# A four-layer graph network: candidate bias in one product behind the gate products, and x3 - n on GpSimd, in the last pass

## The diff under test

Three things in node_gru. The bias of the candidate is widened once to both halves (bias2), and one product of 2 x 256 columns puts it into pN. On TensorE the gate products of both halves now come first, signalled by g0 and g1, then this bias and the candidate's products of both halves, signalled by a new step gn, for which VectorE's q waits; the wait for q of the item two before moves down to the candidate's part, and the gate products wait for rz1 of that item. And d = x3 - n moves from VectorE to GpSimd, where it is the first step of the turn, ahead of the gathers and of e and r.

```diff
--- before.py
+++ after.py
@@ -2153,11 +2153,13 @@
         slots = range(RING)
         x3_in, out_done = ([sm(f"{n}{s}", c) for s in slots] for n in ("x3_in", "out_done"))
         row_in = g["node_in"]
+        widened = sm("hn_bias_widened", c)
+        bias2 = sb("o_bias2", [P, 2, D], BF16, c)
         rows4 = g["E4"]
-        V = Steps(sm("node_vec", c), "rz0:5 d:6 rz1:5 w:6 nm:7 v:6 q:5 st:6 q2:5 ag:6")
-        O = Steps(sm("node_pool", c), "e:7 r:7")
+        V = Steps(sm("node_vec", c), "rz0:5 rz1:5 w:6 nm:7 v:6 q:5 st:6 q2:5 ag:6")
+        O = Steps(sm("node_pool", c), "d:6 e:7 r:7")
         A = Steps(sm("node_act", c), "n:6 x3T:3 out:8 th:5 pf:0")
-        M = Steps(sm("node_mat", c), "t:3 g0:4 g1:4")
+        M = Steps(sm("node_mat", c), "t:3 g0:4 g1:4 gn:4")
 
         t = {n: [sb(f"o_{n}{s}", [P, 2, D], F32, c) for s in range(places)]
              for places, names in ((4, ("v", "out")), (2, ("x3T", "q", "n", "d"))) for n in names}
@@ -2206,6 +2208,8 @@
 
         @block.vector
         def _(dve):
+            nc.vector.tensor_copy(bias2[:, :, :], g["bias_hn"][:, :].unsqueeze(1).to_broadcast([P, 2, D])).then_inc(widened, 1)
+
             def gate(i, j):
 
                 R, G = size(i)
@@ -2220,15 +2224,12 @@
             def turn(now):
                 if i := now.back(5):
                     gate(i, 0)
-                if i := now.back(6):
-                    dve.wait_ge(*A.at(i, "n"))
-                    nc.vector.tensor_tensor(part("d", i), part("x3", i), part("n", i), ALU.subtract).then_inc(V.sem, 1)
                 if i := now.back(5):
                     gate(i, 1)
                 if i := now.back(6):
 
                     R, G = size(i)
-                    dve.wait_ge(*V.at(i, "d"))
+                    dve.wait_ge(*O.at(i, "d"))
                     nc.vector.scalar_tensor_tensor(part("d", i), rz[i.slot % 2][0:R, 0:G, D:2 * D], -1.0, part("d", i),
                                                    ALU.add, ALU.mult).then_inc(V.sem, 1)
                 if i := now.back(7):
@@ -2246,6 +2247,7 @@
 
                     R, G = size(i)
                     dve.wait_ge(*A.at(i, "th"))
+                    dve.wait_ge(*M.at(i, "gn"))
                     nc.vector.scalar_tensor_tensor(part("q", i), rz[i.slot % 2][0:R, 0:G, 0:D], 1.0,
                                                    pN[i.slot % 2][0:R, 0:G, :], ALU.add, ALU.mult).then_inc(V.sem, 1)
                 if i := now.back(6):
@@ -2272,6 +2274,11 @@
         @block.gpsimd
         def _(pool):
             def turn(now):
+                if i := now.back(6):
+                    pool.wait_ge(*A.at(i, "n"))
+                    if old := i.back(2):
+                        pool.wait_ge(*V.at(old, "v"))
+                    nc.gpsimd.tensor_tensor(part("d", i), part("x3", i), part("n", i), ALU.subtract).then_inc(O.sem, 1)
                 if i := now.back(2):
 
                     R, G = size(i)
@@ -2334,6 +2341,8 @@
 
         @block.tensor
         def _(pe):
+            pe.wait_ge(widened, 1)
+
             def lhs(i, j, k):
                 R, G = size(i)
                 o = (j * KC + k) * R
@@ -2358,22 +2367,25 @@
                     pe.wait_ge(*A.at(i, "x3T"))
                     if old := i.back(2):
 
-                        pe.wait_ge(*V.at(old, "q"))
+                        pe.wait_ge(*V.at(old, "rz1"))
                     for j in range(2):
                         if j < G:
                             for k in range(KC):
-                                nc.tensor.matmul(pRZ[2 * s + j][0:R, :], lhs(i, j, k), g["whhT"][:, k, 0:2 * D],
-                                                 start=(k == 0), stop=(k == KC - 1))
-                            nc.tensor.matmul(pN[s][0:R, j, :], g["ones_b"][:, 0:R], g["bias_hn"][:, :],
-                                             start=True, stop=False)
-                            for k in range(KC):
-                                last = nc.tensor.matmul(pN[s][0:R, j, :], lhs(i, j, k), g["whhT"][:, k, 2 * D:3 * D],
-                                                        start=False, stop=(k == KC - 1))
+                                last = nc.tensor.matmul(pRZ[2 * s + j][0:R, :], lhs(i, j, k), g["whhT"][:, k, 0:2 * D],
+                                                        start=(k == 0), stop=(k == KC - 1))
                         else:
 
                             last = nc.tensor.matmul(pRZ[2 * s + j][0:R, 0:1], g["ones_b"][:, 0:R],
                                                     g["bias_hn"][:, 0:1], start=True, stop=True)
                         last.then_inc(M.sem, 1)
+                    if old := i.back(2):
+                        pe.wait_ge(*V.at(old, "q"))
+                    nc.tensor.matmul(pN[s][0:R, 0:G, :], g["ones_b"][:, 0:R], bias2[:, 0:G, :], start=True, stop=False)
+                    for j in range(G):
+                        for k in range(KC):
+                            last = nc.tensor.matmul(pN[s][0:R, j, :], lhs(i, j, k), g["whhT"][:, k, 2 * D:3 * D],
+                                                    start=False, stop=(j == G - 1 and k == KC - 1))
+                    last.then_inc(M.sem, 1)
             turns.run(pe, turn)
 
 
```

## The computation

```python
def _gru_cell(x, h, w_ih, w_hh, b_ih, b_hh):
    gi = x @ w_ih.T + b_ih
    gh = h @ w_hh.T + b_hh
    i_r, i_z, i_n = jnp.split(gi, 3, axis=-1)
    h_r, h_z, h_n = jnp.split(gh, 3, axis=-1)
    r = jax.nn.sigmoid(i_r + h_r)
    z = jax.nn.sigmoid(i_z + h_z)
    n = jnp.tanh(i_n + r * h_n)
    return (1.0 - z) * n + z * h
...
msg = h[edge_src] + relvectors[edge_rel]
red = jax.ops.segment_sum(msg, edge_dst, num_segments=h.shape[0])
return _gru_cell(red, h, w_ih, w_hh, b_ih, b_hh)
...
x = _layernorm(x + _L3_gnn_ref(x, ...), axis=-1)
```

## The kernel as it stood

| | us |
|---|---|
| median of 3 executions | 4693.48 |
| lowest, highest | 4687.99, 4711.31 |
| the profiled execution | 4741.08 |
| its span | 4739.0 |

### One profiled run, no edit

How to read it: one execution, slowest core, us unless ns; L and a number is a source line. 1 busy time by engine, 2 the same in 40 slices (tenths; PEclk the granted TensorE clock), 3 DMA queues, 4 the chain that set the end, 5 groups by cost and what they waited for, 6 DMA issues and landing times. The chain is left out here.

```text
span 4739.0 us, 87438 instructions
## 1 busy us (share of the span) xinstructions
PE 4064.3 (86%) x18429; PEld 2761.6 (58%) x18429; DVE 3747.8 (79%) x12241; ACT 2964.9 (63%) x7184; POOL 2621.1 (55%) x3468
## 2 busy tenths in 40 slices
PE   5888888598888777777468887999998999999998
PEld 4667777476656555555234444666665555555554
DVE  5888999697666557777688875777776999999998
ACT  3989999797777567787434443000006777777776
POOL 5766777476444344443265552766654555555554
PEclk9999999898999889999589998999999999999999
DMA  5999777576999646666477774888874555555554
GB/s 134 241 243 248 268 270 266 188 209 194 284 285 280 205 120 194 183 185 183 127 208 218 215 211 129 241 239 239 238 223 146 162 162 161 162 160 162 162 160 123
DMA packets 767526, 951.08 MB, mean 201 GB/s; under 512 B 142535, under 2 KB 558358, under 8 KB 767228
## 3 DMA queue, kind: packets, MB, share of 16 engines
q1 hardware_dynamic: 641020, 710.70, 49.3%
q0 software_dynamic: 126208, 237.32, 19.1%
HBM read 632.97 MB, written 438.68 MB: 226 GB/s over the span
## 5 line engine op out<-in xcount | busy, mean ns | idle before, releaser
L2365 PE MATMUL o_pRZ<-whhT,o_x3T 128*128 128x512 f32 x1564 | 737.3, 594 | 0.0
L2330 ACT ACTIVATE o_xg<-gi_bias 128x1536 f32<-128x1536 f32 x196 | 287.6, 1468 | 627.8 <-PEq L188 627.8
L665 ACT ACTIVATE d_x<-d_v,d_nm,d_rs 128x256 f32<-128x256 f32 x1173 | 619.5, 708 | 26.1 <-DVE d_nm L533 26.1
L2282 POOL DMA_INDIRECT o_xg<-E,node_i x391 | 491.4, 1257 | 149.5 <-issue 110.9
L2370 PE MATMUL o_pN<-whhT,o_x3T 128*128 128x256 f32 x1564 | 402.7, 380 | 0.0
L743 PE MATMUL d_pH<-W1x,d_x1T 128*128 128x256 f32 x1564 | 399.5, 385 | 0.0
L2365 PEld LDWEIGHTS o_pRZ<-whhT,o_x3T 128*128 128x128 f32 x1564 | 282.6, 191 | 197.5 <-issue 187.5
L2140 PE MATMUL gi_pRZ<-wihT,gi_aT 128*128 128x512 f32 x792 | 374.2, 595 | 0.0
L2370 PEld LDWEIGHTS o_pN<-whhT,o_x3T 128*128 128x128 f32 x1564 | 267.1, 191 | 150.0 <-issue 129.9
L1014 POOL DMA_INDIRECT sum_Xd<-in_x,dst_i x198 | 187.4, 946 | 234.0 <-DVE efeat L1110 138.5
L743 PEld LDWEIGHTS d_pH<-W1x,d_x1T 128*128 128x128 f32 x1564 | 272.4, 194 | 46.0 <-issue 1.4
(11 more groups left out here) (389 smaller groups left out, 11781.7 us busy)
## 6 DMA issues: line engine op xcount, KB each, us to landing
X<-d_x SPq DMA_DIRECT2D x585, 256.0 KB, 2.4
E<-gi_gi SPq DMA_DIRECT2D x198, 384.0 KB, 3.6
d_x<-in_x SPq DMA_DIRECT2D x195, 256.0 KB
o_xg<-X SPq DMA_DIRECT2D x195, 256.0 KB, 4.8
out<-o_out SPq DMA_DIRECT2D x195, 256.0 KB, 3.0
MSG<-n_msg SPq DMA_DIRECT2D x198, 128.0 KB, 2.7
sum_m<-MSG SPq DMA_DIRECT2D x198, 128.0 KB
X<-sum_x SPq DMA_DIRECT2D x198, 128.0 KB
```

What stands on the lines that cost most here:

```text
L665: last = nc.scalar.activation(place(into, i)[0:R, j, :], place(frm, i)[0:R, j, :], ACT.Identity, bias=nm[s][0:R, k, n, j:j + 1], scale=rs[ ...
L2282: nc.gpsimd.indirect_dma_start(out=xg[i.slot][0:R, j, :], out_offset=None, in_=rows4[:, :], in_offset=bass.IndirectOffsetOnAxis(ap=g["node ...
L2330: nc.scalar.activation(xg[i.slot][0:R, 0:G, D:4 * D], g["gi_bias"][0:R, :].unsqueeze(1).to_broadcast([R, G, 3 * D]), ACT.Copy)\
L2365: nc.tensor.matmul(pRZ[2 * s + j][0:R, :], lhs(i, j, k), g["whhT"][:, k, 0:2 * D], start=(k == 0), stop=(k == KC - 1))
```

## Measured

The kernel now needs 12.2% more time.

The changed kernel takes 5275.42 us (median of 4, 5257.65 to 5286.68) against 4702.4 us before (median of 4, 4687.99 to 4713.17): ratio 1.1217, 95% interval 1.1169 to 1.1266. It is 573 us slower. The profiled execution took 5286.68 us.

A forecast was written before the change was run, and what follows sets the result against it. The prediction took a ring through GpSimd, VectorE and ScalarE to bound the changed last pass: 9.0 us a turn against TensorE's 5.82, over some 195 turns 620 us, added to 4693 for 5310 us, range 5200 to 5430.

The forecast's parts named there:

- TensorE bounds the pass before: Last pass before the change: TensorE's matmuls busy all 200 us at 2.4 GHz, a turn of 5.82 us.
- The one wide bias product: TensorE in the last pass: 2 x 256 columns stream as many as two of 256; turn stays near 5.8 us.
- VectorE's saving of 0.69 us: VectorE in the last pass: loses one operation of 0.69 us, worth little since VectorE isn't the bound.
- The rival of the forecast: GpSimd's order closes no ring, r being ready before nm; 5.82 us a turn, 4690 us; within half a per cent 0.03.
- The ring: Last pass: q2, n, d, both gathers, e, r, nm and back to q2 in sequence; sum 9.1 us, taken as 9.0.
- d on GpSimd: Part of the last pass's ring: estimated at 1.3 us, somewhat under twice VectorE's 0.69.
- gathers, e and r: GpSimd's part of the last pass's ring: e, r and both gathers, 4.04 us from the timeline before.
- nm to q2's end: VectorE's part of the last pass's ring: 3.31 us less a wait of 0.48 that falls away, 2.83.
- handovers: Waits between engines in the last pass's ring: three, 0.3 us together.
- the allowance of some tenths: Second gather on GpSimd, 1.47 us, may come down by some tenths with VectorE idle; ring taken as 9.0 us.
- 3.2 us over 195 turns: Last pass: the ring's 9.0 us against 5.82 a turn, over some 195 turns, adds 620 us.
- TensorE idles a third of each turn: TensorE in the last pass: its clock could fall, but 5.8 us stretched by half would stay under the ring.

## Looking back

### Why the forecast of a much slower kernel was right, and where its sum was off

The main cause, stated outright: putting d = x3 - n, which waits for n, ahead of the two gathers and of e and r (the reciprocal root) in GpSimd's in-order program closed a ring through GpSimd, VectorE and ScalarE of 8.8 us a turn, where the turn had been TensorE's 5.8 us. The changed kernel took 573 us more than the kernel before. On the chip of the further runs, where the kernel before took 4727.05 us, d moved ahead of the gathers and nothing else changed gave 5300.32 us (one execution), again 573 more. With d still on GpSimd but behind the gathers it was 4786.24 us, 59 more; with d behind e and r as well, 4741.94 us, 15 more, or 0.3%.

The claims of the forecast, one by one:

1. *TensorE bounds the pass before, at 5.82 us a turn.* Right. It was busy for all of 200 us at the full clock (1.00, that is 2.4 GHz).
2. *The one wide bias product is worth nothing, since it streams the same columns, and TensorE's turn stays.* Right, as far as the runs can tell. With TensorE's part of the change alone the time was 4725.38 us against 4727.05, ratio 1.0006 (0.9978 to 1.0035); the wide product takes 0.22 us of TensorE's chain, each narrow one took 0.11.
3. *VectorE's saving of 0.69 us is worth nothing, as VectorE isn't the bound.* Nothing contradicts it: with d as GpSimd's last step VectorE's busy time fell from 182 to 157 us in 200, and the turn was 5.88 us, not shorter; but that turn still held a ring over GpSimd's d, so it proves little. What d's leaving VectorE would give with no cost on GpSimd was not measured.
4. *A ring closes over q2, n, d, the gathers, e, r, nm and q2.* Right, and shown: the kernel after has VectorE waiting 642.4 us at nm for rs, GpSimd 685.9 us at d for n, and ScalarE 851.5 us at n for q2, where VectorE's nm had no wait before. The rival of the forecast, that r is ready before VectorE reaches nm and TensorE's turn of 5.82 us stays, is thereby out.
5. *The ring is 9.1 us by its parts, taken as 9.0.* Its parts were nearly right, the sum 0.2 to 0.3 us too long. Forecast and measured, in us:

| part | forecast | measured |
|---|---|---|
| q2's end to n's end | 0.67 | 0.66 |
| d on GpSimd | 1.3 | 1.27 |
| gathers, e and r, with the gaps between them | 4.04 | 4.05 |
| nm to q2's end | 2.83 | 2.73 |
| handovers (n to d, r to nm) | 0.3 | 0.11 |
| sum | 9.1 | 8.8 |

The handovers were the term that was most mis-sized, 0.11 us and not 0.3: a wait that ends costs 0.03 to 0.08 us in this trace, not 0.1, and I counted three where the gap between d and the gathers already lay in the 4.05. The path from nm to q2's end took 0.10 us less than forecast. And that the 4.04 for the gathers, e and r fitted is in part luck: the second gather did come down with VectorE idle, from 1.47 us to 0.99, but the first, which had been 1.09, went up to 1.54, with VectorE's w (the product of d with a gate) now beside it. The pair stayed at 2.5 us, so the allowance of some tenths for VectorE being idle gained nothing.

6. *3.2 us over 195 turns, 620 us, and so 5310.* Measured 8.75 - 5.82 = 2.93 us an item over the whole pass, times 195 = 571 us, against 573 between the medians. The forecast took the ring for 0.25 us a turn too long, which makes 49 us. That it lay only 35 us above the measured 5275.42 is for the rest due to its start, 4693 us, which is 9 us under the 4702.4 that the kernel before has with one more execution, and to rounding.
7. *TensorE idles a third of each turn, and its clock could fall at no cost.* Right in kind. TensorE was idle for 50 of 200 us, a quarter and not a third, as part of its work ran slower: over the 200 us from 4400 the granted clock was 0.92, where it had been 1.00 before the change. One fall in the kernel after (length, busy PE, PEld, DVE, ACT, POOL, clock, DMA):

```profile
4406.00:4411.70 5.70, 5.55 (x12) 2.50 (x13) 3.60 (x9) 4.08 (x6) 2.91 (x3) 0.70 0.30 92
4411.70:4415.30 3.60, 2.15 (x10) 1.52 (x8) 1.60 (x4) 0.33 (x1) 1.83 (x3) 1.00 0.43 109
```

Behind 2.30 us in which TensorE was idle the mean was 0.70, partly at 1.2 and partly at 2.4 GHz, and the eight gate products took 5.29 us; behind 1.50 us idle, a turn later, the clock stayed at 1.00, and they took 3.60. From nm to nm (4404.85, 4413.67, 4422.48 us) both turns lasted 8.8 us, the one at a mean clock of 0.81 and the next at 1.00: the ring's parts run on other engines. The forecast's reason was thinner than that: its 5.8 us stretched by half is 8.7, only 0.1 us under the measured ring, and it gave no reason for the half.

How much of the loss is the gathers and how much d: moving d behind the gathers took the turn from 8.75 to 6.10 us, 2.65 us (in the middle of the pass from 8.82 to 6.09, 2.73). In the kernel after the two gathers with their gaps reach from 4409.59 (d's end) to 4412.59, 3.0 us. Most of the difference came back in r, which took 1.06 us with d between the gathers and e, and 0.73 in the changed kernel. The remaining 0.28 us a turn, 6.10 less 5.82, is what a ring without the gathers, with d, e and r one behind the other between n and nm, is longer than TensorE's turn; with e and r ahead of d it is 0.06.

On d's price, the Trainium skill, GPSIMD Engine Reference, section 4.1 (Engine selection), says that a two-input elementwise operation is about 2 times slower on GpSimd than on VectorE. The trace agrees roughly: 1.27 us against 0.69 is 1.84 times. By itself that price was affordable, as GpSimd had been busy for only 118 of 200 us, and 159 with d as its last step, at 0.3% of time; it was d's place in the order that was not.

### What to carry to other kernels

Before a step is moved to an engine with spare time, write down what it waits for and what stands behind it in that engine's program: all of that now waits too. Here two gathers that depended on nothing recent were put behind n, which is made from the last large sum (q2) of VectorE's turn before, and the reciprocal root that VectorE needs stood behind them; independent work belongs ahead of the step that waits, and what others wait for soonest must not stand behind it. A forecast for this is a sum around the ring, from rows of the timeline, compared with the turn of the engine that was the bound.

### What the runs showed of the hardware

In these traces two kinds of GpSimd's operations took longer when they started while VectorE ran an operation whose two large operands are both in SBUF. The small power r, 128x2, took 0.73 us in the changed kernel with VectorE idle, and 0.72 us with d as the last step, where VectorE adds the gates from PSUM beside it; but 1.06 us (1.053 to 1.078 in 156 instances) with d between the gathers and e, where it starts 0.2 us into w, which reads the gates (rz) and d from SBUF. The issue of a gather took 0.99 us with VectorE idle, 1.54 us when it started 0.12 us into w (after), and 1.47 us when it started 0.11 us into v, which reads x3 and d from SBUF (before). Each time the extra (0.33, 0.55, 0.48 us) is less than what was left of VectorE's operation (0.48, 0.57, 0.58 us). No run here took w or v away to show the cause.

The Trainium skill, SBUF — State Buffer, section "SBUF: two separate sides", states that VectorE with two SBUF inputs and a GpSimd operation that reads SBUF exclude each other on a shared pair of ports, and that the one that starts first keeps it for its whole length. GpSimd's side of this fits the traces. VectorE's side is not seen in them. In the kernel before, VectorE's d starts 0.17 us into r, and takes its usual time:

```profile
4100.26 0.71 POOL L2294 TENSOR_TENSOR o_rs<-o_ve,mhalf 128x2 f32<-128x2 f32 x1
...
4100.43 0.69 DVE L2225 TENSOR_TENSOR o_d<-o_xg,o_n 128x512 f32<-128x512 f32 x1
...
4102.44 0.69 DVE L2243 SCALAR_TENSOR_TENSOR o_v<-o_xg,o_d 128x512 f32<-128x512 f32 x1
```

With d between the gathers and e, v starts 0.04 us behind the start of a gather's issue (4106.60 and 4106.56 us), follows nm by 0.03 us as it does with no gather beside it, and takes 0.69 us; over the pass v took 691 to 696 ns there and 691 to 694 in the changed kernel. The issue beside it took 1.09 us, and not 1.47. So here the one that came second lost time only where it was GpSimd.
